# A state-space layer with memory and feed-forward gate on one core: the last step reordered around the last batch's chain, and GpSimd's norm put ahead of its softplus

## The edit

In the middle steps GpSimd does `norm(b + 2)` before `softplus(b + 1)`, and VectorE's `mean_var(b + 2)`, which feeds that norm, moves ahead of `dt_raw(b + 1)`. TensorE does `dt_proj(b + 1)` before `out_proj(b - 1)` and `scores(b)`. ScalarE does `hidden_high(b, 0, 1)` before `conv_start(b + 1, 0)`, and `soft_exp` before `vectors_out`. VectorE does `least` inside the conv of the second half and `attention` before `mlp_out`.

In the last step all five engines' orders change. The last batch gets a bank of its own for the scorer and the choice (`pX`), the banks of `pW` and `pR` are dealt anew, one segment of the last batch goes to another bank (`pS`), and `final` of the last batch is done by VectorE instead of GpSimd. ScalarE's order in the last step follows the same stages and is left out here, as are the waits in `segment`, `logits` and `retrieve` that follow from the banks.

```diff
-        pX = bank[5]
+        def pX(r):
+
+            return pG if r == NB - 1 else bank[5]
+
+        def pS(b, k):
+
+            return pA if (b, k) == (NB - 1, 1) else pY
 
         def pW(r):
 
-            return {NB - 3: pA, NB - 1: pB}.get(r, pG)
+            return {NB - 4: pA, NB - 3: pA, NB - 2: pB, NB - 1: bank[5]}.get(r, pG)
 
         def pR(r):
 
-            return {NB - 3: bank[0], NB - 2: pY}.get(r, bank[1])
+            return {NB - 4: pY, NB - 2: pY, NB - 1: bank[0]}.get(r, bank[1])
 
         S = {n: sem(n) for n in (
             "in_w_in", "weights_in", "small_in", "mlp_in", "w_factor", "setup_step", "consts", "w_T", "w_ev", "w_split", "w_mlp", "w_small", "w_dve",
...
@@ -306,7 +312,10 @@
                 sp_eng.dma_start(seg_l[3:3 + 3 * HEADS, :], parts[:, :, :]).then_inc(S["rows_in"], 16)
 
             def store(r):
-                sp_eng.wait_ge(S["out_ready"], r + 1)
+                if r < NB - 1:
+                    sp_eng.wait_ge(S["out_ready"], r + 1)
+                else:
+                    sp_eng.wait_ge(S["last_ready"], 1)
                 sp_eng.dma_start(out_v[r:r + 1].rearrange("b p j d -> p b j d"), obuf[:, r % 2, :, :].unsqueeze(1)).then_inc(out_done[r % 2], 16)
 
             for n in range(2, 4):
...
@@ -486,10 +499,12 @@
 
             def scorer_row(b):
                 pe.wait_ge(S["h_ready"], b + 1)
-                if has(b, -1):
+                if not has(b, 1):
+                    pe.wait_ge(S["mix_ready"], 3 * NB)
+                elif has(b, -1):
                     pe.wait_ge(S["m_ready"], b)
                     pe.wait_ge(S["vv_ready"], b)
-                mm(pX[:, T:2 * T], sw2_bc[:, :], hsc[:, :], start=True, stop=True).then_inc(S["row_done"], 1)
...
@@ -622,10 +639,10 @@
                 norm_T(b + 1)
                 if has(b, -BLEND):
                     retrieve(b - BLEND)
+                dt_proj(b + 1, 1 - par)
                 if has(b, -1):
                     out_proj(b - 1)
                 scores(b)
-                dt_proj(b + 1, 1 - par)
                 segment(b, 0)
                 if has(b, -1):
                     y_T(b - 1)
...
@@ -664,42 +681,42 @@
                 layer1(b, par, 0)
                 scores(b)
                 segment(b, 0)
+                segment(b, 1)
                 retrieve(b - 4)
                 out_proj(b - 1)
+                segment(b, 2)
                 key_T(b - 2)
-                segment(b, 1)
                 y_T(b - 1)
+                logits(b - 3)
                 layer1(b, par, 1)
-                segment(b, 2)
                 scorer(b - 1)
+                recur(b)
+                gather(b - 2)
                 layer2(b, 0, (0,))
-                gather(b - 2)
-                recur(b)
-                logits(b - 3)
+                pool_vectors(b - 2)
+                attention_T(b - 3)
                 layer2(b, 0, (1,))
-                pool_vectors(b - 2)
                 gated_T(b)
                 layer2(b, 1, (0,))
                 scorer_row(b - 1)
                 out_proj(b)
-                attention_T(b - 3)
                 layer2(b, 1, (1,))
                 logits(b - 2)
                 y_T(b)
+                key_T(b - 1)
                 layer3(b)
-                key_T(b - 1)
                 scorer(b)
                 retrieve(b - 3)
+                scorer_row(b)
+                gather(b - 1)
                 attention_T(b - 2)
-                gather(b - 1)
+                key_T(b)
                 pool_vectors(b - 1)
-                scorer_row(b)
                 retrieve(b - 2)
+                gather(b)
                 logits(b - 1)
-                key_T(b)
-                gather(b)
+                pool_vectors(b)
                 attention_T(b - 1)
-                pool_vectors(b)
                 logits(b)
                 retrieve(b - 1)
                 attention_T(b)
...
@@ -884,8 +901,8 @@
                 decay_exp(b, 0)
                 if has(b, -1):
                     y_T_out(b - 1)
+                hidden_high(b, 0, 1)
                 conv_start(b + 1, 0)
-                hidden_high(b, 0, 1)
                 conv_start(b + 1, 1)
                 decay_exp(b, 1)
                 if has(b, -1):
@@ -898,10 +915,10 @@
                 conv_tanh(b + 1, 0)
                 z_tanh(b + 1)
                 cum_out(b + 1)
+                if has(b, -ATTEND):
+                    soft_exp(b - ATTEND)
                 if has(b, -PICK):
                     vectors_out(b - PICK)
-                if has(b, -ATTEND):
-                    soft_exp(b - ATTEND)
                 mlp_tanh(b)
                 conv_tanh(b + 1, 1)
                 if has(b, -ATTEND):
...
+
+                o = fin[:, r % 2, :, :]
+                dve.wait_ge(S["out_ready"], r - 1)
+                dve.wait_ge(S["base_ready"], r + 1)
+                dve.wait_ge(S["fin0_ready"], r + 1)
+                v.tensor_tensor(o, fin0[:, r % 2, :, :], base[:, r % 2, :, :], ALU.add).then_inc(S["last_step"], 1)
+                dve.wait_ge(S["last_step"], 1)
+                v.tensor_tensor(o, o, gall[:, r, :, :], ALU.mult).then_inc(S["last_step"], 1)
+                dve.wait_ge(S["last_step"], 2)
+                dve.wait_ge(out_done[r % 2], 16 * (r // 2))
+                v.tensor_tensor(obuf[:, r % 2, :, :], o, xall[:, r, :, :], ALU.add).then_inc(S["last_ready"], 1)
 
             normed(0)
             dve.wait_ge(S["w_split"], 1)
@@ -1194,17 +1224,14 @@
                 xT_low(b + 1, 1 - par)
                 if has(b, 2):
                     stats(b + 2, par, half + 1)
+                if has(b, 2):
+                    dve.wait_ge(S["stats"], TJ * (b + 3))
+                    dve.wait_ge(S["norm_kept"], 2 * b + 4)
+                    mean_var(b + 2)
                 dt_raw(b + 1)
                 if has(b, -BLEND):
                     retrieved(b - BLEND)
-                if has(b, 2):
-
-
-                    dve.wait_ge(S["stats"], TJ * (b + 3))
-                    dve.wait_ge(S["norm_kept"], 2 * b + 4)
                 dt_recip(b + 1)
-                if has(b, 2):
-                    mean_var(b + 2)
                 mixing(b, 0)
                 hidden_low(b, 0, 1)
                 if has(b, -PICK):
@@ -1214,13 +1241,14 @@
                 mixing(b, 2)
                 hidden_low(b, 1, 0)
                 hidden_low(b, 1, 1)
-                conv(b + 1, 1)
+                conv(b + 1, 1, (0, 1))
+                if has(b, -ATTEND):
+                    least(b - ATTEND)
+                conv(b + 1, 1, (2,))
                 conv_silu(b + 1, 0)
                 if has(b, -ATTEND):
-                    least(b - ATTEND)
+                    attention(b - ATTEND)
                 mlp_out(b)
-                if has(b, -ATTEND):
-                    attention(b - ATTEND)
                 gated(b)
                 z_gate(b + 1)
                 if has(b, 2):
@@ -1231,31 +1259,32 @@
                 keys(b - 2)
                 hidden_low(b, 0, 0)
                 mixing(b, 0)
+                mixing(b, 1)
                 retrieved(b - 4)
+                mixing(b, 2)
+                hidden_low(b, 0, 1)
                 choose(b - 2)
-                mixing(b, 1)
-                hidden_low(b, 0, 1)
-                mixing(b, 2)
+                least(b - 3)
+                attention(b - 3)
                 gated(b)
-                least(b - 3)
                 hidden_low(b, 1, 0)
-                attention(b - 3)
                 keys(b - 1)
                 hidden_low(b, 1, 1)
                 least(b - 2)
-                mlp_out(b)
                 choose(b - 1)
                 attention(b - 2)
+                mlp_out(b)
                 keys(b)
                 retrieved(b - 3)
+                choose(b)
+                retrieved(b - 2)
                 least(b - 1)
-                choose(b)
                 attention(b - 1)
-                retrieved(b - 2)
                 least(b)
                 attention(b)
                 retrieved(b - 1)
                 retrieved(b)
+                final(b)
 
             steps(step, last_step)
...
@@ -1437,9 +1466,9 @@
                 if has(b, -1):
                     rms(b - 1)
                 skip_x(b)
-                softplus(b + 1)
                 if has(b, 2):
                     norm(b + 2)
+                softplus(b + 1)
                 if has(b, -PICK):
                     keep_onehot(b - PICK)
                 if has(b, -BLEND):
@@ -1453,10 +1482,10 @@
                 scale_x(b)
                 rms(b - 1)
                 skip_x(b)
+                final(b - 4)
+                base_sum(b - 3)
                 keep_onehot(b - 2)
-                final(b - 4)
                 rms(b)
-                base_sum(b - 3)
                 base_sum(b - 2)
                 keep_onehot(b - 1)
                 final(b - 3)
@@ -1465,7 +1494,6 @@
                 final(b - 2)
                 base_sum(b)
```

(92 more changed lines are left out.)

## What the kernel has to compute

```python
xn = layernorm(x)                                  # x: (16, 256, 128)
s = attn(xn)                                       # below
g = silu(ffn(xn))                                  # 256 -> 512 -> 512 -> 128, weights +1 or -1, relu between
return x + s * g

def attn(x):
    xn = rmsnorm(x) * norm_w
    z, xBC, dt = split(xn @ in_w.T)
    xBC = silu(causal depthwise conv of 4 taps(xBC)); xs, Bm, Cm = split(xBC)
    dt = softplus(dt + dt_bias)                    # 4 heads
    y = scan: h = h * exp(dt * A) + dt * xs * Bm; y = h . Cm
    y = rmsnorm((y + D * xs) * silu(z)) * gnorm_w @ out_w.T
    scores = sigmoid(relu(y @ scorer_w1.T) @ scorer_w2.T)
    pool = (y of the best 50 tokens whose score is over 0.5) @ summ_w.T
    attn = softmax(masked (y @ q_w.T) @ (pool @ k_w.T).T / 4)
    retrieved = attn @ (pool @ v_w.T)
    gate = sigmoid(concat(y, retrieved) @ gate_w.T)
    return x + y + gate * retrieved * (mean(scores) > 0.3 and pool not empty)
```

## The kernel as it stood

| what | before |
|---|---|
| median of 3 runs | 448.89 us (447.43 to 449.92) |
| profiled execution, its own time | 447.14 us |
| span of that execution's instructions | 445.4 us |
| busy: TensorE, VectorE, GpSimd, ScalarE | 380.4, 313.9, 307.3, 235.5 us |
| 301 to 326 us (a middle step and some): busy TensorE, VectorE, GpSimd | 22.66, 19.96, 19.59 of 25 us, granted clock 1.00 |
| 401 to 411 us: TensorE busy, granted clock | 9.52 of 10 us, 1.00 |
| 411 to 421 us | 7.39 of 10 us, 0.61 |
| 421 to 431 us | 7.54 of 10 us, 0.50 |
| 431 to 441 us | 8.28 of 10 us, 0.50 |
| one `final` operation on GpSimd (`fin` from `fin` and `base`), mean | 726 ns |

### Profiler output for the unedited kernel

The page is one execution under the profiler, slowest core; times in us unless marked ns, Lnnn a source line. Parts: engine busy times, 40 slices in busy tenths (PEclk is TensorE's granted clock), DMA queues, the critical chain, the costliest instruction groups (busy, mean ns, idle before and its releaser), DMA issues.

```text
span 445.4 us, 9074 instructions
## 1 busy us (share of the span) xinstructions
PE 380.4 (85%) x2744; PEld 281.7 (63%) x2744; DVE 313.9 (70%) x868; ACT 235.5 (53%) x659; POOL 307.3 (69%) x823
## 2 busy tenths in 40 slices
PE   2279898989898989899898989898998989899774
PEld 1146767676766766767666667667676666676452
DVE  3876868889687586868797875868687968554130
ACT  2225665665664547575655655475755556536221
POOL 5876776768578486868787784868787876623243
PEclk9999999999997999999999988999999999899555
DMA  5100000000000000000000000000000000000000
GB/s 132 30 1 14 14 1 15 1 14 2 14 2 25 1 3 24 2 26 3 25 2 25 2 26 1 2 27 0 15 1 14 1 14 1 15 12 1 1 24 24
DMA packets 14616, 6.24 MB, mean 14 GB/s; under 512 B 4036, under 2 KB 14568, under 8 KB 14568
## 3 DMA queue, kind: packets, MB, share of 16 engines
q1 hardware_dynamic: 12648, 5.64, 4.5%
q10 hardware_dynamic: 1920, 0.02, 0.2%
HBM read 3.36 MB, written 2.10 MB: 12 GB/s over the span
## 4 chain that ended last, share of the span: by engine, by line
PE 38%; DVE 37%; ACT 13%; issue 7%; POOL 3%; DMA 1%; DVEq 0%; POOLq 0%; ACTq 0%
DVE acc L1067 13%; DVE h_lo L1088 6%; PE bank L595 5%; ACT acc L746 3%; DVE mix L1096 3%; PE bank L597 3%; PE bank L578 3%; DVE beats L1133 2%; PE bank L492 2%; PE bank L464 2%; DVE gth L1113 2%; ACT h_hi L775 2%; DVE xbc L1075 2%; PE bank L475 2%; PE bank L418 2%
## 5 line engine op out<-in xcount | busy, mean ns | idle before, releaser
L1067 DVE SCALAR_TENSOR_TENSOR acc<-bank,cw,acc 128x253 f32<-128x253 f32 (+2 forms) x192 | 77.5, 472 | 0.0
L519 PE MATMUL bank<-h_hi,k 128*128 128x256 f16 x256 | 58.4, 272 | 10.8 <-DVE h_lo L1088 10.8
L1088 DVE SCALAR_TENSOR_TENSOR h_lo<-bank,h_hi 128x512 f16<-128x512 f32 x64 | 44.0, 689 | 29.2 <-ACT h_hi L775 28.9
L520 PE MATMUL bank<-h_lo,k 128*128 128x256 f16 x256 | 58.4, 272 | 0.0
L775 ACT ACTIVATE h_hi<-bank 128x512 f16<-128x512 f32 x64 | 37.9, 593 | 25.8 <-PE bank L520 25.2
L519 PEld LDWEIGHTS bank<-h_hi,k 128*128 128x128 f16 x256 | 25.9, 101 | 17.8 <-ACT h_hi L775 13.7
L1339 POOL TENSOR_TENSOR dtx<-xtok,dt 128x512 f32<-128x512 f32 x16 | 21.5, 1344 | 21.3 <-ACT xtok L786 11.6
L746 ACT ACTIVATE acc<-bank,cb_sb,cw 128x256 f32<-128x256 f32 x64 | 32.6, 560 | 1.7 <-PE bank L394 1.5
L1096 DVE TENSOR_TENSOR mix<-decay,bank 128x512 f32<-128x512 f32 x48 | 31.2, 673 | 2.1 <-ACT decay L781 2.0
L781 ACT ACTIVATE decay<-bank 128x512 f32<-128x512 f32 x48 | 28.6, 597 | 6.4 <-PE bank L442 6.3
L1365 POOL TENSOR_TENSOR sp<-sp,nums 128x8 f32<-128x8 f32 x112 | 24.4, 218 | 8.8
(11 more groups left out here) (231 smaller groups left out, 1212.1 us busy)
## 6 DMA issues: line engine op xcount, KB each, us to landing
xall<-in_L_attn_x SPq DMA_DIRECT2D x16, 128.0 KB, 2.2
out<-obuf SPq DMA_DIRECT2D x16, 128.0 KB, 1.9
seg_r<-parts SPq DMA_DIRECT2D x48, 2.0 KB
inw_ld<-in_L_attn_in_w SPq DMA_DIRECT2D x1, 384.0 KB
k_ld<-in_L_ffn_k SPq DMA_DIRECT2D x1, 256.0 KB, 3.0
seg_l<-parts SPq DMA_DIRECT2D x16, 6.0 KB
outw_ld<-in_L_attn_out_w SPq DMA_DIRECT2D x1, 128.0 KB, 4.3
gatew_ld<-in_L_attn_gate_w SPq DMA_DIRECT2D x1, 128.0 KB, 3.6
```

What stands on the lines that cost most here:

```text
L519: mm(o, k1_16[:, k, m * P:(m + 1) * P], h1_hi[:, k, :], start=k == 0, stop=False)
L520: last = mm(o, k1_16[:, k, m * P:(m + 1) * P], h1_lo[:, k, :], start=False, stop=k == FB - 1)
L1067: v.scalar_tensor_tensor(acc[:, c, late:], src[:, i * T:(i + 1) * T - late], cw[:, c, k:k + 1], acc[:, c, late:], ALU.mult, ALU.add).then_ ...
L1088: v.scalar_tensor_tensor(lo[:, c, :], F[half][:, :].rearrange("p (c t) -> p c t", c=2), 0.0, hi[:, c, :], ALU.max, ALU.subtract).then_inc( ...
```

## Forecast, written ahead of the run

VectorE was taken to set the pace of a 24 us middle step; 448.9 us plus 17 us lost in the middle steps less 5.5 us gained in the last gave about 460 us, 8 times in 10 between 450 and 467 us.

## Measured

The edit cost 2.8% of the run time.

| | before | after |
|---|---|---|
| median | 449.4 us (447.43 to 452.92, 4 runs) | 462.67 us (459.2 to 464.43, 4 runs) |
| ratio to before | | 1.0277, 95% interval 1.0188 to 1.0365 |
| span of the profiled execution | 445.4 us | 460.2 us |
| start of `xtok` of the first and of the last batch | 33.9, 384.8 us | 33.8, 410.6 us |
| from there to the end of the span | 60.6 us | 49.6 us |

What follows compares the result with a forecast made beforehand.

Steps and rivals of the forecast that it cites:

- The mechanism of the middle steps: Middle steps: norm first delays the softplus's first operation 3.8 us; VectorE's reciprocal, mixing and hidden_low wait; 1.2 to 1.4 us a step.
- The low half: VectorE's hidden_low(b, 0, 1) in a middle step: starts about 2.7 us late, after 1.07 us of earlier idle time absorbs a part.
- The wait of 1.26 us before the gate's tanh product: VectorE in a middle step: the change gives back this 1.26 us, since attention is now done in it.
- The sum over the middle steps: The 14 steps that have a norm: about 1.2 to 1.4 us lost in each, some 17 us together.
- The earlier dt_proj gains nothing: Middle steps: doing dt_proj earlier gains nothing, because VectorE then only waits longer at dt_recip.
- The gain of the last step: Last step: hidden TensorE waits, elementwise operations on VectorE and a later clock drop together give 5.5 us.
- The forecast of 1 us for the clock: Last step: some TensorE work may move in front of the drop of the granted clock, put at 1 us.
- The waits: Last step: ranking the last batch ahead of other TensorE work hides about 3 us of waits for onehot and attention.
- the elementwise end: Last step: the last three elementwise operations move from GpSimd to VectorE, at an estimated half the time, gaining about 1.5 us.
- The strongest way to the other side: Whole kernel: delay at dt_recip absorbed, steps stay 24 us, last step gains 8 us, 441 us; faster by over 0.5% got 0.14.
- Its other half: Last step, in the 441 us case against the forecast: it gains 8 us.

## Review

### Why the prediction was right, and which of its terms were not

**Main cause.** The kernel got slower because GpSimd computes the norm's factors, a chain of 4.8 us, ahead of the softplus. With only these two calls in the old order the changed kernel takes 436.7 us instead of 462.7, and its first fifteen steps take 350.6 us instead of 376.8, about as many as before the change (350.8). The new last step gains, by itself (440.0 us against 448.6 before), but less than the norm's place costs. (A step is counted here from one batch's `xtok`, a copy by ScalarE, to the next one's. The first four of the fifteen have fewer stages; a clean step is one of the eleven later ones at full clock.)

**The mechanism of the middle steps was right.** The prediction said that VectorE would stand still at the reciprocal that needs the first operation of the softplus, and that mixing, the low half of the first feed-forward layer's result and TensorE's layer 2 would wait behind it. VectorE now waits 4.58 us there instead of 0.32, in an order that it can't leave; the Trainium skill says the same of its queue ("DVE: scalar operands, raw-bit mode, write accounting and state across instructions", section 5: it "is one in-order queue"), and the trace agrees, since `mix`, which comes next in VectorE's order, starts only 0.12 us after the reciprocal does. The low half was forecast 2.7 us late and came 2.4 us late. The wait of 1.26 us before the gate's tanh product went away, as forecast. A clean middle step grew from 23.97 to 24.98 us, 1.0 us where 1.2 to 1.4 was forecast. (The prediction's own numbers, 2.7 less 1.26, give 1.4 us, which is 20 us in 14 steps; it took 17.) With the reciprocal moved behind the choice of tokens, with the norm still first, the kernel took 447.7 us: 15 of the 26 us came back.

**The sum over the middle steps was mis-sized.** It was put at 17 us for 14 steps and measured 26.0 us (376.8 against 350.8 us for the fifteen steps, in the traces of after and before). Two things were left out:
- The granted clock. The late low half makes TensorE wait 2.3 us before layer 2 instead of 0.7. In some steps the clock then falls from 1.00 to about 0.5 (the lower of its two levels, 1.2 GHz), and a step takes 26.5 us (once 28.2) instead of 25.0. Six of the eleven later steps were such, against two before (of 26.9 us); counted with their lengths over clean steps, 11.0 us against 5.8, so 5.3 us more. This part varies: in the trace with the last batch's final operations put back on GpSimd and the same middle steps, five steps were such, 7.8 us over clean ones. The Trainium skill ("TensorE: Matmul & The Clock Gate", "What's actually happening") has the clock at these two levels, by how busy the engine has been; the trace agrees on the levels, with 1.00 before such a fall and 0.50 to 0.53 behind it. The waits were the larger part of the norm's cost: against the changed kernel with the norm behind, TensorE's busy time in the fifteen steps grew by 4.6 us (325.3 to 330.0) with the same work, and its idle time by 21.6 us.
- The first four steps. They have fewer stages and took 18 to 23 us before. They lost 10.8 us, which is 2.7 a step and not 1.2. Of these, 4.9 us don't come from the norm's place: with the norm behind the softplus again these steps still took 87.2 us against 82.2 before. They come from the other reorderings of the middle step, which the prediction priced at nothing or at a gain; which one is not shown. The other 5.9 us come from the norm's place, and moving the reciprocal away brought back only 0.4 of them (92.6 us against 93.1). The late end of the softplus is a likely reason, and the granted clock was lower there (0.94 against 1.00 before), but no run takes the two apart.

**"The earlier dt_proj gains nothing"** held as far as the trace shows it: VectorE's 1.52 us wait for its result went away and became part of the wait at the reciprocal. With the norm back behind the softplus, all reorderings of the middle steps together left the fifteen steps at 350.6 us. But there they gave 5.2 us in the eleven later steps, of which the clean ones took 22.9 to 23.4 us instead of 23.97, and lost 4.9 us in the first four.

**The gain of the last step was mis-sized too**, forecast as 5.5 us and measured as 11.0 (60.6 to 49.6 us from the last batch's `xtok` to the end). By its parts:
- The forecast of 1 us for the clock was the term that failed. TensorE does the same work in that stretch, and its busy time fell from 47.2 to 41.5 us, 5.6 us, because the clock falls for good at about 441 us, with 19 us to go, instead of at 413, with 32 us to go, and because a piece at half clock near the stretch's start is gone. With one order put back, the feed-forward's product ahead of the choice of the last but one batch, the clock fell at 437 us and the stretch took 53.4 us. About 3.4 of the 5.6 us are not from the last step's order: in the kernel before, the clock fell to half for some 3 us just behind the start of the stretch. With the new last step alone, on the kernel before, it did so too, and fell for good some 24 us before the end; the stretch took 52.5 us, of which TensorE was busy 45.0. So the new order itself gave 2.2 us of clock where 1 was forecast.
- The waits were forecast at about 3 us and the elementwise end at 1.5. TensorE's idle time in the stretch fell by 5.4 us (13.4 to 8.1). Of that, 1.1 us is the last batch's three elementwise operations on VectorE, where one of the operations takes 0.43 us against 0.72 on GpSimd; with it back on GpSimd the stretch took 50.7 us.

**Why the time was still inside the range.** In part by luck. The two errors have opposite signs: 9.0 us too little loss and 5.5 us too little gain. 449.4 + 26.0 - 11.0 is 464.4 us by the traces, 462.7 was measured, 460 forecast. The strongest way to the other side, that the delay at the reciprocal is absorbed, did not happen: a clean step went from 23.97 to 24.98 us, and each of the first four grew by 1.8 us or more. Its other half, a last step that gains 8 us or more, did.

### What to carry to other kernels

On an engine that works in a fixed order, ask of every call that moves not how long it is but which other engine waits for the call behind it, and what stands behind that wait: a chain of two-element operations, 4.8 us on an engine with slack, cost 26 us in 14 steps here. When a delay opens an idle stretch on TensorE, count the clock with it, in the middle and at the end. In the last stretch here the clock, once it had fallen, stayed at 0.50 to the end, so it paid to have it fall 19 us and not 32 us before the end. In the middle steps it came back after some 3 us. A change that bundles a gain and a loss should be timed in its two halves; the half that gained was worth 9 us alone, and all but the norm's place was worth 12. A sum over steps that comes out as before can hide a gain and a loss too, so compare the first steps of a pipeline apart from the full ones.

### What the runs showed of the hardware that was not expected

In the changed kernel the granted clock fell after TensorE's 2.3 us wait for `h_lo` in some steps and not in others of the same order: the step from 178.41 to 203.40 us had full clock (1.00), those beside it had not (0.94 in the mean of each).

Which of two engines starts first decided who paid. In the changed kernel GpSimd's `dtx` starts just ahead of VectorE's `xbc`, whose two inputs both lie in SBUF. GpSimd's row and VectorE's row:

```profile
336.94 1.12 POOL L1368 TENSOR_TENSOR dtx<-xtok,dt 128x512 f32<-128x512 f32 x1 [2.60 <-ACT xtok L803]
```

```profile
337.08 1.53 DVE L1092 SCALAR_TENSOR_TENSOR xbc<-cth,acc 128x512 f32<-128x512 f32 x1
```

In the kernel before `xbc` starts first, at 314.36, and takes 0.69 us, and `dtx` is the one that takes longer:

```profile
314.47 1.47 POOL L1339 TENSOR_TENSOR dtx<-xtok,dt 128x512 f32<-128x512 f32 x1 [0.76 <-issue]
```

Over the kernel `xbc` went from 22.4 to 36.8 us busy. The Trainium skill ("SBUF — State Buffer", "SBUF: two separate sides") says that the pair of ports that the two engines share is an exclusive lock, which goes to whoever starts first for the whole instruction. The traces agree: the one that starts second takes 0.35 us (`dtx`) or 0.84 us (`xbc`) longer than it does in the other order. The step's loss does not need this: with only the norm moved ahead on the kernel before, `xbc` kept its 0.68 us, and a clean step still grew from 23.97 to 25.4 us. How much of the changed kernel's 1.0 us comes from it was not tried.
